# Last steps of a decoder's attention: the last sequence's sums, turn and projection moved ahead of the router, one-hot and count of the sequence before it

## Chip, cores and metric

One Trainium2 chip, one of its cores. The metric is the device time of one execution in microseconds (us); lower is better. Engines are PE (TensorE, matmul), DVE (VectorE), ACT (ScalarE), POOL (GpSimd) and SP (SyncE, which issues most transfers).

## What is computed

One decoder layer on 16 sequences of 256 tokens of 256 numbers: a gated state-space mixer, cross attention with 16 heads, and a mixture of eight experts, each with residual and layer norm. The change touches the end of the attention and the routing in front of the experts:

```python
        out = jnp.einsum('bhqk,bhkd->bhqd', attn, v)
        out = out.transpose(0, 2, 1, 3).reshape(B, N, C)
        return out @ Wo.T + bo
...
        probs = jax.nn.softmax(t @ Wr, axis=-1)
        idx = jnp.argmax(probs, axis=-1)
        pmax = jnp.max(probs, axis=-1)
        onehot = jax.nn.one_hot(idx, E, dtype=jnp.int32)
        pos = jnp.sum(jnp.cumsum(onehot, axis=0) * onehot, axis=-1) - 1
        kept = pos < cap
        flat = idx * cap + jnp.minimum(pos, cap - 1)
...
    x = _layernorm(x + _L0_xattn_ref(x, ctx_1024, ctx_1024, L0_xattn_Wq, L0_xattn_bq, L0_xattn_Wk, L0_xattn_bk, L0_xattn_Wv, L0_xattn_bv, L0_xattn_Wo, L0_xattn_bo), axis=-1)
    x = _layernorm(x + _L0_ffn_ref(x, L0_ffn_Wr, L0_ffn_W1, L0_ffn_W2), axis=-1)
```

The place of a token in its expert is a running count over all tokens, so sequence 15's count needs sequence 14's counts to have been added up.

## The kernel before, in words

Three stages follow each other: the mixer (`mixer_in`), the attention with the routing (`attend`), the experts (`experts`). `attend` runs the sequences in a software pipeline: each engine has its own list of steps in program order, and semaphores tie the lists together. A sequence goes through scores, exponentials, weighted sums, projection, norm, router and the sending of its rows into a table in memory, spread over five steps of the pipeline. After the last full step there are no more sequences to start, and each engine's remaining work is written out by hand, one call per piece. X, Y and Z are the sequences 13, 14 and 15; Y is the second last and Z the last. The order of these calls alone sets the order on each engine.

The pieces, in the order in which one sequence needs them, with the line of the instruction that the profile names:

- `scores_t` (PE, L891) and `exps` (ACT, L1091, eight for a sequence) give the weights `pt`; `weigh` (PE, L906, four for a sequence) sums the values with them into `ps_o`.
- `sums_out` (ACT, L1064) copies half of `ps_o` into `oraw`; `sums_by_query` (PE, L919, once per half of the queries, t = 0 and 1) turns it; `normed` (DVE, L1264 and L1265) divides by the sums into `onrm`. The two halves use the same bank one after the other: the second `sums_by_query` waits for the first `normed`.
- `turn_normed` (PE, L852), `normed_out` (ACT, L1086), `project_out` (PE, L926): the turn and the output projection.
- `residual2` (DVE, L1272 and L1184), `var2` (DVE, L1191, L1279), `rstd2` (POOL, L757), `x2_of` (DVE, L1199, L1202): residual and norm, into `pay`; then `kept_stats` and `kept_var` (DVE, L1184, L1191, L1211).
- `turn_x2` (PE, L852, from `pay`), `x2_out` (ACT, L1097), `router` (PE, L935): the logits.
- `top_of` (DVE, L1217, L1221), `hot_of` (DVE, L1228 to L1234), `count` (PE, L945 to L948), `picked`, `placed`, `slotted`, `sent_to` (DVE, L1238 to L1257): one-hot, count and the row numbers `dest`. `top_off` and `gate_sum` (ACT, L1074, L1080) make the gate's sum, which `slotted` needs.
- POOL sends the rows of `pay` to `dest` (L785, two transfers for a sequence). On POOL the order for Y and Z is: `rstd2` of Z, the sends of Y, the third norm of Z (L767, L771), the sends of Z.

PE's work for Z goes into a bank of its own, `ps_d`; Y's and all routing go through `ps_e`. When the sends of both parities have landed, SP issues the loads of the first expert's rows (L732), and after a barrier the experts start: L1479 turns these rows, L1492 is the first matmul of the hidden layer.

The waits that matter to the change: `turn_x2` waits for `x2_done`, which `x2_of` sets; `sums_by_query` of half 0 waits for `oraw_hi`, which the second `sums_out` sets; `x2_of` of Z waits for POOL's `rstd2`:

```python
            def sums_by_query(j, t):
                if t == 0:
                    pe.wait_ge(s["oraw_hi"], j + 1)
                    if bank(j) is ps_e:
                        need(pe, s["place_done"], j)
                else:
                    pe.wait_ge(s["on_done"], 2 * j + 1)
```

Of the kernel before, what the change touches and what calls it, by code (L numbers as in the profile page):

```python
# [530 lines left out]
def attend(nc, T, PS, sem, c, dram):  # L531
# [53 lines left out]
    s = c["s"]  # L585
# [20 lines left out]
    X, Y, Z = B - 3, B - 2, B - 1  # L606
# [23 lines left out]
    with nc.Block() as block:  # L630
# [178 lines left out]
        def _(pe):  # L809
# [75 lines left out]
            def scores_t(j, p, k):  # L885
                if k == 0:
                    pe.wait_ge(s["m_in"], j * 32 + 32)
                need(pe, s["exp_done"], NP * j + k)
                for t in range(KT):
                    for side, base in enumerate(SIDES):  # L890
                        mm = pe.matmul(ps_a[:, side, t, :], kst[base:base + MR + 1, p, k, t * P:(t + 1) * P],  # L891
                                       qst[base:base + MR + 1, p, k, :], start=True, stop=True, skip_group_check=True)
                mm.then_inc(s["att_mm"], 1)

            def weigh(j, p, g):

                pe.wait_ge(s["exp_done"], NP * j + PV // 2 * (g + 1))
                if g == 0:
                    pe.wait_ge(s["v_out"], j + 1)
                    need(pe, s["oraw_lo"], j)  # L900
                if g == NG4 // 2:
                    need(pe, s["oraw_hi"], j)
                for t in range(KT):
                    for i in range(PV):
                        h = PV * g + i
                        mm = pe.matmul(ps_o[VW * i:VW * (i + 1), g, :], vals[:, p, t, h, :],  # L906
                                       pt[:, h // 2 % 4, h % 2, t, :],
                                       start=(t == 0), stop=(t == KT - 1), skip_group_check=True)
                mm.then_inc(s["pv_mm"], 1)
# [8 lines that stand above are left out]
                for g in range(4):  # L918
                    mm = pe.transpose(bank(j)[:, g * P:(g + 1) * P], oraw[:, g, t * P:(t + 1) * P], eye[:])  # L919
                mm.then_inc(s["ot_mm"], 1)  # L920

            def project_out(j, t):
                if t == 0:
                    pe.wait_ge(s["ont_out"], j + 1)
                for k in range(KD):
                    mm = pe.matmul(bank(j)[:, t * D:(t + 1) * D], ont[:, k, t * P:(t + 1) * P], w["o"][:, k, :],  # L926
                                   start=(k == 0), stop=(k == KD - 1), skip_group_check=True)
                if t == KT - 1:
                    mm.then_inc(s["oproj_mm"], 1)
# [9 lines left out]
            def count(j):  # L939

                pe.wait_ge(s["hot_ready"], j + 1)
                need(pe, s["carry_ready"], j)
                for t in range(KT):
                    here = ps_e[:, t * E:(t + 1) * E]
                    pe.matmul(here, tri[:], hot[:, t, :], start=True, stop=False, skip_group_check=True)  # L945
                    if t:
                        pe.matmul(here, ones_b[:], hot[:, 0, :], start=False, stop=False, skip_group_check=True)
                    mm = pe.matmul(here, ones_b[:], carry[:], start=False, stop=True, skip_group_check=True)  # L948
                mm.then_inc(s["cum_mm"], 1)
# [5 lines left out]
            def turn_x2(j, p):  # L955
                pe.wait_ge(s["x2_done"], j + 1)
                if not isinstance(j, int) or j + 2 < B:
                    pe.wait_ge(s["m_out"], j + 3)
                turn(ps_e, pay[:, p], s["x2t_mm"])
# [66 lines left out]
            scores_t(Z, 1, 6)  # L1026
            weigh(Z, 1, 2)
            scores_t(Z, 1, 7)
            turn_x2(Y, 0)
            weigh(Z, 1, 3)  # L1030
            router(Y)
            sums_by_query(Z, 0)
            sums_by_query(Z, 1)
            count(Y)
            turn_normed(Z)
            project_out(Z, 0)
            project_out(Z, 1)
            turn_x2(Z, 1)
            router(Z)
            count(Z)  # L1040
# [2 lines left out]
        def _(act):  # L1043
# [15 lines left out]
            def sums_out(j, half_of, done):  # L1059

                act.wait_ge(s["pv_mm"], NG4 * j + NG4 // 2 * (half_of + 1))
                need(act, s["ot_mm"], 2 * j)
                two = slice(2 * half_of, 2 * half_of + 2)
                nc.scalar.copy(oraw[:, two].rearrange("p g t -> p (g t)"), ps_o[:, two].rearrange("p g t -> p (g t)")  # L1064
                               ).then_inc(done, 1)
# [6 lines left out]
            def top_off(j):  # L1072
                act.wait_ge(s["top_out"], j + 1)
                nc.scalar.mul(ntop[:], top[:, :, 0], -1.0).then_inc(s["ntop_out"], 1)  # L1074

            def gate_sum(j):
                act.wait_ge(s["ntop_out"], j + 1)
                need(act, s["pay_ready"], j)
                for t in range(KT):
                    op = nc.scalar.activation(el[:, t, :], lg[:, t, :], ACT.Exp, bias=ntop[:, t:t + 1],  # L1080
                                              accum_out=den[:, t:t + 1])
                op.then_inc(s["den_done"], 1)

            def normed_out(j):
                act.wait_ge(s["ont_mm"], j + 1)
                nc.scalar.copy(ont[:].rearrange("p k t -> p (k t)"), bank(j)[:]).then_inc(s["ont_out"], 1)  # L1086

            def exps(j, k):
                act.wait_ge(s["att_mm"], NP * j + k + 1)
                need(act, s["pv_mm"], NG4 * j + k // 2 - 1)  # L1090
                nc.scalar.activation(pt[:, k % 4].rearrange("p s t q -> p (s t q)"),  # L1091
                                     ps_a[:].rearrange("p s t q -> p (s t q)"), ACT.Exp
                                     ).then_inc(s["exp_done"], 1)

            def x2_out(j):
                act.wait_ge(s["x2t_mm"], j + 1)
                nc.scalar.copy(x2t[:].rearrange("p k t -> p (k t)"), ps_e[:]).then_inc(s["x2t_out"], 1)  # L1097
# [60 lines left out]
            exps(Z, 5)  # L1158
            exps(Z, 6)
            exps(Z, 7)  # L1160
            x2_out(Y)
            sums_out(Z, 1, s["oraw_hi"])
            top_off(Y)
            gate_sum(Y)
            normed_out(Z)
            x2_out(Z)
            top_off(Z)
            gate_sum(Z)
# [2 lines left out]
        def _(dve):  # L1171
# [37 lines left out]
            def kept_var(rc, i):  # L1209
                mean_var(rc, st3, mv3, s["stats3"], i)  # L1210
                nc.vector.tensor_scalar(ve3[:], mv3[:, :, 1], EPS / 4, None, ALU.add  # L1211
                                        ).then_inc(s["var3_ready"], 1)

            def top_of(i):
                need(dve, s["ntop_out"], i)
                dve.wait_ge(s["logit_mm"], i + 1)
                nc.vector.tensor_copy(lg[:].rearrange("p t e -> p (t e)"), ps_e[:, 0:KT * E]).then_inc(s["lg_out"], 1)  # L1217
                dve.wait_ge(s["vo_row"], 1)
                dve.wait_ge(s["lg_out"], i + 1)
                for t in range(KT):  # L1220
                    op = nc.vector.max(top[:, t, :], lg[:, t, :])  # L1221
                op.then_inc(s["top_out"], 1)

            def hot_of(rc, i):
                dve.wait_ge(s["vo_row"], 1)
                dve.wait_ge(s["top_out"], i + 1)
                for t in range(KT):
                    op = nc.vector.max_index(where[:, t, :], top[:, t, :], lg[:, t, :])  # L1228
                rc.done(op)
                rc.done(nc.vector.tensor_copy(expert[:], where[:, :, 0]))  # L1230
                for t in range(KT):
                    op = nc.vector.tensor_scalar(hot[:, t, :], c["kinds"][:], expert[:, t:t + 1], None, ALU.is_equal)
                op.then_inc(s["hot_ready"], 1)
                rc.done(nc.vector.tensor_scalar(slot0[:], expert[:], float(CAP), -1.0, ALU.mult, ALU.add))  # L1234
# [125 lines left out]
            x2_of(Y, 0)  # L1360
            kept_stats(Y, 0)
            kept_var(ry, Y)
            top_of(Y)
            hot_of(ry, Y)
            normed(oz, Z, 0)
            normed(oz, Z, 1)
            picked(Y)
            placed(Y)
            slotted(Y, 0)
            sent_to(Y, 0)  # L1370
            residual2(Z)
            var2(oz, Z)
            x2_of(Z, 1)
            kept_stats(Z, 1)
            kept_var(rz, Z)
# [438 lines left out]
```

## Time and profile before

| | |
|---|---|
| median of 3 timed runs | 903.51 us (901.86 to 905.09) |
| the profiled execution | 901.87 us |
| its span | 900.1 us |
| mean granted TensorE clock | 0.934 |
| busy: PE, DVE, ACT, POOL | 89%, 66%, 45%, 39% of the span |

The span runs from the first to the last instruction; the 1.77 us between it and the execution's time lie around the program. The mixer fills the first 200 us or so, the attention the time up to about 635, the experts the rest. All that the change touches lies between 604 and 636 us, where PE is busy about half of the time.

### The profile page before, as it was taken

To read this page: it belongs to the slowest core of one execution; us is meant where nothing else is said; L and a number is where in the kernel's file an instruction comes from. 1 tells how busy PE (TensorE), PEld (TensorE's weight loads), DVE (VectorE), ACT (ScalarE), POOL (GpSimd) and SP (SyncE) were. 2 spreads that over 40 slices of the span, in tenths; PEclk is the share of its full clock that TensorE was granted. 3 is DMA by queue.
4 is the path that set the end of the run, shared out by engine and by line. 5 is a ranking of instruction groups with operands and counts; after the bars stand their busy time and mean duration, and the time that the engine had idled before them with its cause. 6 is when DMAs were issued, how large, how long until landed. Compare 5 with 4: busy or idle time off the path is not lost. (4 is left out here: it accounts for less than half of the span.)

```text
span 900.1 us, 16453 instructions
## 1 busy us (share of the span) xinstructions
PE 797.8 (89%) x5682; PEld 624.4 (69%) x5682; DVE 594.1 (66%) x1452; ACT 402.8 (45%) x644; POOL 349.8 (39%) x288
## 2 busy tenths in 40 slices
PE   8998986888999999999999998885499999999992
PEld 6776764555766666666766666544399999999991
DVE  6889862466677787777787777634266666666652
ACT  5665641135545655545655546451244233423320
POOL 1333341322445545445545533224322355235522
PEclk9999996689999999999999999875599999999997
DMA  4113901445345444545534534130322442244000
GB/s 147 32 48 96 283 26 44 146 135 148 117 144 170 123 145 135 159 122 169 155 116 133 158 98 145 55 108 29 128 95 89 124 127 96 93 127 150 22 29 19
DMA packets 76080, 100.92 MB, mean 112 GB/s; under 512 B 11065, under 2 KB 63522, under 8 KB 76024
## 3 DMA queue, kind: packets, MB, share of 16 engines
q1 hardware_dynamic: 72568, 92.06, 34.2%
q0 software_dynamic: 3456, 8.13, 2.5%
q8 instruction: 32, 0.52, 0.3%
q14 instruction: 24, 0.20, 0.1%
HBM read 65.47 MB, written 35.74 MB: 112 GB/s over the span
## 5 line engine op out<-in xcount | busy, mean ns | idle before, releaser
L1291 DVE TENSOR_REDUCE nmax<-ps_m 128x4 f32<-128x1024 f32 x128 | 156.6, 1223 | 51.1 <-PE ps_m L881 48.7
L1091 ACT ACTIVATE pt<-ps_a 128x1024 f32<-128x1024 f32 x128 | 131.4, 1027 | 103.7 <-PE ps_a L891 102.3
L1559 ACT ACTIVATE hid<-ps_h 128x640 fp32r<-128x640 f32 x64 | 45.1, 705 | 143.9 <-PE ps_h L1492 143.9
L1492 PE MATMUL ps_h<-xt,w_hi 128*128 128x320 f32 x512 | 100.7, 319 | 1.0 <-DVE xt L1574 1.0
L881 PE MATMUL ps_m<-kst,qst 48*128 48x256 f32 x512 | 66.5, 338 | 28.3 <-DVE nmax L1291 22.1
L881 PEld LDWEIGHTS ps_m<-kst,qst 48*128 48x128 f32 x512 | 39.7, 191 | 64.5 <-DVE nmax L1291 32.7
L1609 DVE SCALAR_TENSOR_TENSOR hid<-ps_h,hid 128x640 fp32r<-128x640 f32 x64 | 52.8, 825 | 47.8 <-ACT hid L1559 47.4
L1659 POOL DMA_INDIRECT out_rows<-gated,token x40 | 49.8, 1246 | 88.4 <-issue 88.4
L1492 PEld LDWEIGHTS ps_h<-xt,w_hi 128*128 128x128 f32 x512 | 79.5, 190 | 4.4 <-DVE hid L1609 2.4
L753 POOL TENSOR_TENSOR half<-kq,half 128x512 fp32r<-128x512 f32 x32 | 41.6, 1300 | 103.2 <-ACT half L1057 103.2
L1506 PE MATMUL ps_y<-w,hid 128*128 128x512 f32 x320 | 80.1, 392 | 0.0
L195 POOL TENSOR_TENSOR gated<-xh,sgate 128x512 f32<-128x512 f32 x32 | 41.9, 1311 | 85.2 <-ACT xh L351 85.1
L454 DVE SCALAR_TENSOR_TENSOR conv<-ps_xh,taps,conv 128x510 f32<-128x510 f32 (+2 forms) x96 | 71.7, 747 | 3.4
L906 PE MATMUL ps_o<-pt,vals 128*32 128x256 f32 x1024 | 72.0, 401 | 0.0
L1506 PEld LDWEIGHTS ps_y<-w,hid 128*128 128x128 f32 x320 | 57.7, 189 | 10.3
L844 PE MATMUL ps_d<-w_out_sb,y 128*128 128x256 f32 x240 | 59.3, 392 | 1.1 <-ACT kq L1048 1.0
L1492 PE MATMUL ps_h<-xt,w_lo 128*128 128x320 f32 x256 | 58.7, 310 | 0.0
L785 POOL DMA_INDIRECT rows_dram<-pay,dest x32 | 33.2, 1036 | 64.6 <-DVE dest L1257 55.9
L891 PE MATMUL ps_a<-qst,kst 49*128 49x256 f32 x512 | 54.6, 292 | 2.5 <-ACT pt L1091 2.3
L844 PEld LDWEIGHTS ps_d<-w_out_sb,y 128*128 128x128 f32 x240 | 44.9, 197 | 8.1 <-issue 2.6
L1647 POOL TENSOR_TENSOR w<-gated,w 128x2048 fp32r<-128x2048 f32 x8 | 39.1, 4883 | 23.5 <-ACT w L1548 23.4
L1323 DVE TENSOR_TENSOR r<-ps_d,x2b 128x512 f32<-128x512 f32 x15 | 10.4, 692 | 54.7 <-POOL x2b L749 34.2
(204 smaller groups left out, 1628.0 us busy)
## 6 DMA issues: line engine op xcount, KB each, us to landing
halves_dram<-half SPq DMA_DIRECT2D x64, 256.0 KB, 2.5
gated<-in_w SPq DMA_DIRECT2D x16, 1024.0 KB, 5.2
kst<-halves_dram SPq DMA_DIRECT2D x64, 128.0 KB, 2.6
qst<-halves_dram SPq DMA_DIRECT2D x64, 128.0 KB, 2.9
rows_dram<-blank SPq DMA_DIRECT2D x1, 5160.0 KB, 20.3
gated<-rows_dram SPq DMA_DIRECT2D x7, 645.0 KB, 4.1
x_raw<-in_x_t SPq DMA_DIRECT2D x8, 512.0 KB, 4.1
xres<-in_x SPq DMA_DIRECT2D x16, 256.0 KB, 3.4
```

The lines of the kernel that those rows point to most:

```text
L454: op = nc.vector.scalar_tensor_tensor(out[:, :, late:S], ps[:, :, 0:S - late], taps[:, m, k:k + 1], out[:, :, late:S], ALU.mult, ALU.add)
L844: mm = pe.matmul(ps_d[:, t * D:(t + 1) * D], y[:, m, t * P:(t + 1) * P], w["out"][:, m, :], start=(m == 0), stop=(m == MH - 1), skip_group ...
L881: mm = pe.matmul(ps_m[:, side, t, :], qst[base:base + MR, p, k, t * P:(t + 1) * P], kst[base:base + MR, p, k, :], start=True, stop=True, s ...
L891: mm = pe.matmul(ps_a[:, side, t, :], kst[base:base + MR + 1, p, k, t * P:(t + 1) * P], qst[base:base + MR + 1, p, k, :], start=True, stop ...
L906: mm = pe.matmul(ps_o[VW * i:VW * (i + 1), g, :], vals[:, p, t, h, :], pt[:, h // 2 % 4, h % 2, t, :], start=(t == 0), stop=(t == KT - 1), ...
L1091: nc.scalar.activation(pt[:, k % 4].rearrange("p s t q -> p (s t q)"), ps_a[:].rearrange("p s t q -> p (s t q)"), ACT.Exp).then_inc(s["exp ...
L1291: nc.vector.tensor_reduce(nmax[:, q, :, :, h // 2].rearrange("p t s -> p s t"), ps_m[:], AX.X, ALU.max, negate=True).then_inc(s["max_done" ...
L1492: mm = pe.matmul(ps_h[:, f % 2, c2, 0:HC], w1[a][:, p, k, f * P:(f + 1) * P], xt[:, b, p, k, c2 * HC:(c2 + 1) * HC], start=(n == 0 and k = ...
L1506: pe.matmul(ps_y[:, (p + t) % 2, 0:2 * D], hid[:, HI, f, t * P:(t + 1) * P], w2[:, p, f].rearrange("p a d -> p (a d)"), start=(f == 0), st ...
L1559: nc.scalar.activation(hid[:, HI, f, :].rearrange("p (c n) -> p c n", c=2), ps_h[:, f % 2, :, 0:HC], ACT.Relu).then_inc(s["hid_hi"], 1)
L1609: nc.vector.scalar_tensor_tensor(hid[:, LO, f, :].rearrange("p (c n) -> p c n", c=2), ps_h[:, f % 2, :, 0:HC], 0.0, hid[:, HI, f, :].rearr ...
L1659: nc.gpsimd.indirect_dma_start(out=dram["out"], out_offset=bass.IndirectOffsetOnAxis(ap=token[:, p, t:t + 1], axis=0), in_=new[:, p, t, :] ...
```

## The change

Only the order of calls changes, on three engines; nothing is added or left out. POOL's and SP's lists stay as they are.

```diff
             scores_t(Z, 1, 7)
+            weigh(Z, 1, 3)
             turn_x2(Y, 0)
-            weigh(Z, 1, 3)
+            sums_by_query(Z, 0)
             router(Y)
-            sums_by_query(Z, 0)
             sums_by_query(Z, 1)
-            count(Y)
             turn_normed(Z)
             project_out(Z, 0)
             project_out(Z, 1)
+            count(Y)
             turn_x2(Z, 1)
...
             exps(Z, 7)
+            sums_out(Z, 1, s["oraw_hi"])
             x2_out(Y)
-            sums_out(Z, 1, s["oraw_hi"])
             top_off(Y)
+            normed_out(Z)
             gate_sum(Y)
-            normed_out(Z)
             x2_out(Z)
...
             kept_var(ry, Y)
+            normed(oz, Z, 0)
             top_of(Y)
+            normed(oz, Z, 1)
             hot_of(ry, Y)
-            normed(oz, Z, 0)
-            normed(oz, Z, 1)
+            residual2(Z)
+            var2(oz, Z)
             picked(Y)
             placed(Y)
             slotted(Y, 0)
             sent_to(Y, 0)
-            residual2(Z)
-            var2(oz, Z)
             x2_of(Z, 1)
```

What this does to the instructions of two engines is shown at three places. A row is one instruction (xN: N alike): line, operation, output and inputs, size.

PE, from Y's turn to Z's projection, before:

```order
L891 MATMUL ps_a<-qst,kst 128x256 x4
L852 MATMUL ps_e<-eye,pay 128x128 x4
L906 MATMUL ps_o<-pt,vals 32x256 x8
L935 MATMUL ps_e<-w_r_sb,x2t 128x8 x4
L919 MATMUL ps_d<-eye,oraw 128x128 x8
L945 MATMUL ps_e<-hot,tri_b 128x8
L948 MATMUL ps_e<-carry,ones_b 128x8
L945 MATMUL ps_e<-hot,tri_b 128x8
L947 MATMUL ps_e<-hot,ones_b 128x8
L948 MATMUL ps_e<-carry,ones_b 128x8
L852 MATMUL ps_d<-eye,onrm 128x128 x4
L926 MATMUL ps_d<-w_o_sb,ont 128x256 x4
```

The same place on PE in the changed kernel:

```order
L891 MATMUL ps_a<-qst,kst 128x256 x4
L906 MATMUL ps_o<-pt,vals 32x256 x8
L852 MATMUL ps_e<-eye,pay 128x128 x4
L919 MATMUL ps_d<-eye,oraw 128x128 x4
L935 MATMUL ps_e<-w_r_sb,x2t 128x8 x4
L919 MATMUL ps_d<-eye,oraw 128x128 x4
L852 MATMUL ps_d<-eye,onrm 128x128 x4
L926 MATMUL ps_d<-w_o_sb,ont 128x256 x4
L945 MATMUL ps_e<-hot,tri_b 128x8
L948 MATMUL ps_e<-carry,ones_b 128x8
```

Z's last sums (L906) now stand ahead of Y's turn (L852 from `pay`), Y's router (L935) stands between the two halves of L919, and Y's count (L945 to L948) stands behind Z's projection.

DVE, around Y's logits and Z's division, before:

```order
L1211 TENSOR_SCALAR ve<-mv 128x2
L1217 COPY lg<-ps_e 128x16
L1221 MAX top<-lg 128x8 x2
L1228 MAX_INDEX where<-top,lg 128x8 x2
L1230 CAST expert<-where 128x2
L1232 TENSOR_SCALAR hot<-kinds_sb,expert 128x8 x2
L1234 TENSOR_SCALAR slot<-expert 128x2
L1264 RECIPROCAL rec<-ps_d 128x16
L1265 TENSOR_TENSOR onrm<-ps_d,rec 128x256
```

The same place on DVE in the changed kernel:

```order
L1211 TENSOR_SCALAR ve<-mv 128x2
L1264 RECIPROCAL rec<-ps_d 128x16
L1265 TENSOR_TENSOR onrm<-ps_d,rec 128x256
L1217 COPY lg<-ps_e 128x16
L1221 MAX top<-lg 128x8 x2
L1264 RECIPROCAL rec<-ps_d 128x16
L1265 TENSOR_TENSOR onrm<-ps_d,rec 128x256
L1228 MAX_INDEX where<-top,lg 128x8 x2
```

The first half's division stands ahead of Y's logits, the second behind their maxima, and the search for the index and the one-hot behind both.

DVE, from Z's residual (the `r` there is `r2`) to Z's norm (L1199), before:

```order
L1272 TENSOR_TENSOR r<-ps_d,gated 128x512
L1184 BN_STATS st<-r 128x6 x2
L1191 BN_AGGR mv<-st 128x2 x2
L1279 TENSOR_SCALAR ve<-mv 128x2
L1199 TENSOR_SCALAR pay<-r,mv,ve 128x256 x2
```

The end of the same place on DVE in the changed kernel:

```order
L1279 TENSOR_SCALAR ve<-mv 128x2
L1238 TENSOR_TENSOR sel<-ps_e,hot 128x16
L1240 TENSOR_TENSOR carry<-carry,hot 128x8
L1244 TENSOR_REDUCE place<-sel 128x2
L1246 TENSOR_TENSOR carry<-carry,hot 128x8
L1250 TENSOR_SCALAR over<-place 128x2
L1251 TENSOR_TENSOR slot<-slot,place 128x2
L1253 RECIPROCAL pay<-den 128x2
L1257 TENSOR_TENSOR dest<-slot,over 128x2
L1199 TENSOR_SCALAR pay<-r,mv,ve 128x256 x2
```

The eight instructions that find Y's row numbers now stand between Z's variance (L1279) and Z's norm; they stood ahead of the residual before.

## Rows read from the trace of the kernel before

**Rows 1.** The page: granted TensorE clock in 40 equal slices of 22.5 us, in tenths.
```profile
PEclk9999996689999999999999999875599999999997
```

**Rows 2.** Timeline, PE: start us, us, engine, line, operation, tiles, count, [idle before <-releaser].
```profile
586.55 1.06 PE L935 MATMUL ps_e<-w_r_sb,x2t 128*128 128x8 f32 x8
...
600.72 1.99 PE L926 MATMUL ps_e<-w_o_sb,ont 128*128 128x256 f32 x8
...
603.08 1.07 PE L906 MATMUL ps_o<-pt,vals 128*32 128x256 f32 x16
...
606.47 0.66 PE L852 MATMUL ps_e<-eye,pay 128*128 128x128 f32 x4 [1.70 <-DVE pay L1199]
607.06 1.60 PE L906 MATMUL ps_o<-pt,vals 128*32 128x256 f32 x16
608.59 1.88 PE L935 MATMUL ps_e<-w_r_sb,x2t 128*128 128x8 f32 x8
610.31 1.09 PE L919 MATMUL ps_d<-eye,oraw 128*128 128x128 f32 x4
613.04 1.11 PE L919 MATMUL ps_d<-eye,oraw 128*128 128x128 f32 x4 [1.63 <-DVE onrm L1265]
...
614.97 1.12 PE L852 MATMUL ps_d<-eye,onrm 128*128 128x128 f32 x4 [0.70 <-DVE onrm L1265]
616.76 3.78 PE L926 MATMUL ps_d<-w_o_sb,ont 128*128 128x256 f32 x8 [0.68 <-ACT ont L1086]
...
645.55 1.41 PE L1492 MATMUL ps_h<-xt,w_hi 128*128 128x320 f32 x4 [1.01 <-DVE xt L1574]
```

**Rows 3.** Timeline, ACT, 604 to 617 us.
```profile
604.81 1.02 ACT L1091 ACTIVATE pt<-ps_a 128x1024 f32<-128x1024 f32 x1 [0.59 <-PE ps_a L891]
...
608.71 0.59 ACT L1064 COPY oraw<-ps_o 128x512 f32<-128x512 f32 x1 [0.95 <-PE ps_o L906]
...
616.12 0.59 ACT L1086 COPY ont<-ps_d 128x512 f32<-128x512 f32 x1 [4.08 <-PE ps_d L852]
```

**Rows 4.** Timeline, DVE, 605 to 624 us.
```profile
605.63 0.79 DVE L1199 TENSOR_SCALAR pay<-r,mv,ve 128x256 f32<-128x256 f32 x2 [0.84 <-POOL ve L757]
...
610.57 0.17 DVE L1217 COPY lg<-ps_e 128x16 f32<-128x16 f32 x1 [2.81 <-PE ps_e L935]
...
612.27 0.26 DVE L1264 RECIPROCAL rec<-ps_d 128x16 f32<-128x16 f32 x1
...
614.83 0.16 DVE L1238 TENSOR_TENSOR sel<-ps_e,hot 128x16 f32<-128x16 f32 x1
...
615.49 0.16 DVE L1257 TENSOR_TENSOR dest<-slot,over 128x2 int32<-128x2 f32 x1
620.57 0.69 DVE L1272 TENSOR_TENSOR r<-ps_d,gated 128x512 f32<-128x512 f32 x1 [4.92 <-PE ps_d L926]
...
622.44 0.17 DVE L1279 TENSOR_SCALAR ve<-mv 128x2 f32<-128x2 f32 x1
623.44 0.79 DVE L1199 TENSOR_SCALAR pay<-r,mv,ve 128x256 f32<-128x256 f32 x2 [0.84 <-POOL ve L757]
```

**Rows 5.** Timeline, POOL, 622 to 633 us.
```profile
622.69 0.72 POOL L757 TENSOR_TENSOR ve<-ve,power 128x2 f32<-128x2 f32 x1 [11.17 <-DVE ve L1279]
...
631.90 1.09 POOL L785 DMA_INDIRECT rows_dram<-pay,dest  x1 [2.58 <-DVE dest L1257]
```

**Rows 6.** Waits of SP's queue, 580 to 645 us: us in total, times, longest.
```profile
SPq L729 <- DMA rows_dram<-pay,dest: 6.0, 1, 6.0
```

**Rows 7.** Windows of 1 us: busy us (instructions) of PE, PEld, DVE, ACT, POOL, then PEclk, DMA share, GB/s.
```profile
607.00:608.00 1.00, 1.00 (x16) 0.50 (x16) 0.62 (x4) 0.59 (x1) 0.83 (x1) 0.73 0.27 96
...
647.00:648.00 1.00, 1.00 (x5) 1.00 (x5) 0.00 (x0) 0.00 (x0) 1.00 (x1) 0.50 0.49 188
648.00:649.00 1.00, 1.00 (x8) 1.00 (x7) 0.00 (x0) 0.12 (x1) 1.00 (x1) 0.79 0.00 0
```

**Rows 8.** POOL's power for the second norm, all sequences: duration ns min/median/max.
```profile
L757 POOL TENSOR_TENSOR ve<-ve,power x16: 707/707/728, 240.3 to 622.7; 128x2 f32<-128x2 f32 x16
```

## Prediction

> **What bounds the kernel now.** Over the whole span PE is the busiest engine, but the change lies where it isn't. The clock row of the page comes first [rows 1]: the granted clock is near full from slice to slice, except in two slices early on and in the four from 563 to 652 us (8, 7, 5, 5). That is the end of the attention: no sequence is left to fill PE, and what remains is one chain from engine to engine. There the timelines of each engine are read side by side, and in every row the bracket: what ended the idle time.
>
> Backwards from the end: SP waits 6.0 us for the last rows that POOL sends [rows 6], POOL's first send of Z waits for DVE's row numbers [rows 5], and these come at the end of Z's norm, turn, router and count. The norm waits for POOL's power, that for Z's variance, and Z's residual for Z's projection [rows 4, 5]. So Z's chain ends the stage, and every microsecond that Z's projection ends earlier should move all that follows.
>
> Now the stretch ahead of it, as it is. ACT's last exponential of Z runs from 604.81 for 1.02, to 605.83 [rows 3]. PE could then weigh Z's last heads, but the next in its list is Y's turn, which waits for Y's norm on DVE (605.63 and 0.79: 606.42) [rows 4]. The turn starts at 606.47, the weighing at 607.06, Y's router at 608.59 for 1.88, and only at 610.31 the first half of Z's sums [rows 2]. It ends at 611.40, but DVE has begun Y's logits at 610.57 and takes Z's division at 612.27, right behind the one-hot and without idle time [rows 4]. PE stands 1.63 before the second half, which starts at 613.04 and ends at 614.15; turn and projection follow to 620.54 [rows 2].
>
> **The change, part by part.** The sum follows the new order with the durations of these rows, engine by engine.
>
> *Weighing ahead of Y's turn.* It starts 0.04 behind the last exponential, at 605.87. The clock still was full then; it fell inside the microsecond that begins at 607 (mean 0.73) [rows 7]. So I take the 1.07 of the weighing at full clock, not the 1.60 that this one took half way through the fall [rows 2]: it ends at 606.94. Y's turn then finds its input ready since 606.42, with 0.5 to spare, and takes 0.66 to 607.60. Beside it ACT copies Z's sums, 0.59 [rows 3], from 606.99 to 607.58, and then Y's turned rows, to 608.2.
>
> *First half of Z's sums ahead of Y's router.* It needs the copy and PE: 607.65, plus 1.10 at half clock, 608.75. DVE is free now, so the division (0.26, and 0.42 behind it, 0.71 in all from 612.27 to its end) is done by 609.50. Y's router takes PE from 608.75 for 1.88 to 610.63 and covers the whole division; that is why its stay on Z's path costs nothing new, since it stood on it before as well. The second half runs from 610.63 to 611.73, against 614.15: 2.4 earlier. Rows that follow each other on PE overlap by some 0.1 (606.47 plus 0.66 is past 607.06), which I left out; with it the gain is 2.65.
>
> As a check, by causes: the wait for Y's norm goes (606.47 less 605.87: 0.6), the wait of 1.6 between the halves goes, and the weighing is 0.5 shorter because it comes before the clock's fall. Together 2.7; the first two, 2.2, don't hang on the clock.
>
> *Y's logits and one-hot.* The logits come at 610.7 and with the two maxima take DVE about 0.55, while the second half of Z's sums runs for 1.1: nothing. The index and one-hot go behind the second division, into the 4.92 in which DVE waits for the projection [rows 4]: nothing. ACT's gate sums move behind its copy of Z's turn (0.59, rows 3) into idle time as well.
>
> *Y's count behind Z's projection.* It frees nothing on Z's path, since PE waited 0.70 for the division there anyway [rows 2]. It must be done when DVE asks for it behind Z's variance, about 2.0 after the projection's end (620.54 to 622.61); five matmuls of 8 columns take a fraction of that.
>
> *Y's row numbers between Z's variance and Z's norm.* Eight small DVE instructions, 614.83 to 615.65: 0.82. The norm waits 0.84 for POOL's power there [rows 4], so the block just fits: 0 to 0.1. POOL reads for its power while DVE works beside it now; for the 16 sequences, with DVE mostly at work on maxima beside it, the power took 707 to 728 ns [rows 8], so I take 0.02 and as the bound 0.1.
> The Trainium skill's page GPSIMD Engine Reference, section 1 (Specifications), says more: POOL shares its SBUF interface with VectorE and contends with instructions that read two SBUF inputs. Four of the eight are such; were all of their 0.15 to 0.16 us added to the power, the sum would be 1.9 instead of 2.5. The narrow spread of the rows speaks against it, but the maxima read PSUM and one input, so no row here shows the case itself.
>
> *Sends of Y.* Their row numbers are now ready only when Z's power is, and POOL sends Y's rows right behind that power, as before. If they start 0.8 later, it comes out of the 2.58 that POOL idles before Z's send [rows 5]: nothing.
>
> Everything behind Z's norm is the same in order and moves as one block. The sum is 2.4 to 2.65 less 0.1: **2.5 us**. Bounds: 1.6 if Y's norm comes no later than Z's exponential (then the 0.6 is none) and the weighing is slow in both; 3.0 if the overlaps all count. Against the profiled execution that is 901.87 to 899.4 us; this execution was at the low end of the three timed runs, 1.64 below their median. Against the median 903.51 it gives **901.0 us**, 0.28% less. About 0.3%, or 2.7 us, is what a measurement of this kernel can tell from no change.
>
> **The rivals.**
>
> *A: the clock gives half of it back.* In the experts the first hidden matmuls start at 645.55 at half clock, and the clock rises only within the microsecond from 648 [rows 2, 7]. If the rise stays at its time on the chip's own beat and not with the work, 2.5 us more of PE-bound work run at 1.2 instead of 2.4 GHz, and 1.25 of the gain goes: 902.3 us. For it: PE is without a gap from 645.55, so there the clock alone sets the pace. Against it: one execution can't tell what a rise hangs on, and over several the beat should fall anywhere, so the mean gain stays.
> That the clock's watching runs freely and isn't restarted by a kernel is what the Trainium skill says in TensorE: Matmul & The Clock Gate, Part 1; by that rule A can be true of single executions and not of their median.
>
> *B: the clock holds longer.* PE idles less between 605 and 612 us than before. If the fall therefore comes one stretch later, turn and both halves of the sums run in 0.66 instead of 1.1 and the router in 1.06 (at 586.55) instead of 1.88 [rows 2]: 1.7 more, 899.3 us. If it held to the projection, which took 1.99 for Y and 3.78 for Z [rows 2], 1.8 more again: 897.5. Against it: PE still waits at three places there, and the router moves only 8 columns per matmul; the clock stayed low through it before.
>
> *C: Y's norm is late.* Z's sums still stand behind Y's turn. In this execution the turn's input is 0.5 us earlier than needed; an execution whose Y is more than that behind pays it in full, and with 1.5 later the gain is 1: 902.5.
>
> *D: Y's row numbers hold up Z (slower).* They now stand ahead of Z's norm on DVE and need the count, the one-hot and ACT's gate sum of Y, all moved back. From the point where one of these ends later than Z's variance (about 620.1 in the new order) each us costs one us of Z's norm. By the sum the count ends near 618.5 and the gate sum before it, so 1.6 are to spare; to come out 2.7 slower the block would have to be 6.8 late: 906.2 or more. Nothing in the rows makes that.
>
> **How the numbers follow.** Forecast 0.62 (901.0; its own range 899.4 to 902.6 with bounds and the spread of runs), A 0.14, B 0.13, C 0.07, D 0.04. The range leaves out D and the far ends: 898.6 to 903.3. The forecast lies almost on the bound of 2.7, so 0.47 of its 0.62 share falls on faster (0.29); B adds 0.12, A and C 0.03: faster 0.44. Slower is D with 0.04 and 0.01 for disturbed medians: 0.05. Same is the rest, 0.51.
>
> **What would show it.** Right: between Z's two halves of L919 the router and no idle time; the weighing starts within 0.1 of the last exponential's end; Z's residual about 15 us behind that end became about 12; the norm L1199 of Z waits about 0.84 for POOL as before; the distance from Z's residual to SP's loads unchanged. Wrong: PE waiting at Y's turn with Z's weighing done (C); the eight instructions of Y ending behind POOL's power or waiting for the count (D); a gain in the attention's end that is gone 20 us into the experts (A); Z's projection in about 2 us (B).

## The result, and the profile after

| | before | changed |
|---|---|---|
| median | 904.68 us (8 runs, 901.86 to 907.53) | 898.04 us (8 runs, 897.13 to 899.86) |
| ratio to before, 95% interval | | 0.9930 (0.9914 to 0.9946) |
| the profiled execution, its span | 901.87, 900.1 us | 899.15, 897.4 us |

The change takes 0.7% off, about 6.3 us: more than twice the 2.5 that were forecast, and below the range. The three runs shown ahead of the prediction also lay 1.2 us below the median of all eight.

The spans of the two profiled executions differ by 2.7 us only, because they come to the changed place at different times: ACT's last exponential of Z ends at 605.83 before [rows 3] and at 608.54 after. So everything below is counted from that end. ACT in the changed kernel (start us, us, engine, line, operation, tiles, count, idle time before):

```profile
607.52 1.02 ACT L1091 ACTIVATE pt<-ps_a 128x1024 f32<-128x1024 f32 x1 [0.60 <-PE ps_a L891]
609.81 0.59 ACT L1064 COPY oraw<-ps_o 128x512 f32<-128x512 f32 x1 [1.26 <-PE ps_o L906]
```

PE in the changed kernel, same columns:

```profile
608.60 1.07 PE L906 MATMUL ps_o<-pt,vals 128*32 128x256 f32 x16 [1.12 <-ACT pt L1091]
609.60 0.66 PE L852 MATMUL ps_e<-eye,pay 128*128 128x128 f32 x4
610.45 0.66 PE L919 MATMUL ps_d<-eye,oraw 128*128 128x128 f32 x4 [0.19 <-ACT oraw L1064]
611.22 1.06 PE L935 MATMUL ps_e<-w_r_sb,x2t 128*128 128x8 f32 x8
612.13 0.64 PE L919 MATMUL ps_d<-eye,oraw 128*128 128x128 f32 x4
613.58 0.66 PE L852 MATMUL ps_d<-eye,onrm 128*128 128x128 f32 x4 [0.81 <-DVE onrm L1265]
614.91 1.99 PE L926 MATMUL ps_d<-w_o_sb,ont 128*128 128x256 f32 x8 [0.68 <-ACT ont L1086]
```

The order is as forecast: the weighing starts 0.06 behind the exponential, the copy costs 0.19, the router fills the stretch between the halves without idle time. What is not as forecast is the second column. The halves take 0.66 and 0.64 instead of 1.1, the router 1.06 instead of 1.88, the turn 0.66 instead of 1.12, the projection 1.99 instead of 3.78 [rows 2]. The windows of the changed kernel say why (busy us of PE, PEld, DVE, ACT, POOL, then granted clock, DMA share, GB/s):

```profile
604.00:612.00 8.00, 6.46 (x62) 3.97 (x61) 4.49 (x16) 4.01 (x5) 3.74 (x5) 1.00 0.07 26
612.00:617.00 5.00, 3.52 (x24) 2.66 (x23) 2.18 (x15) 1.36 (x6) 2.21 (x2) 1.00 0.15 52
617.00:621.00 4.00, 0.35 (x3) 0.34 (x3) 3.81 (x19) 0.00 (x0) 0.97 (x2) 0.83 0.01 2
621.00:635.00 14.00, 2.94 (x17) 2.36 (x15) 3.44 (x24) 1.47 (x6) 7.04 (x7) 0.50 0.27 87
```

The clock stays at its upper level (2.4 GHz) until Z's projection is done, and falls only in the stretch after 617, in which PE waits for Z's norm. Before, it fell in the microsecond from 607 [rows 7].

Distances from the end of the last exponential, in us:

| to | before | changed | difference |
|---|---|---|---|
| the end of Z's second half (L919) | 8.32 | 4.23 | -4.1 |
| the start of Z's residual (L1272) | 14.74 | 8.46 | -6.3 |
| SP's loads of the experts' rows (L732) | 29.95 | 23.75 | -6.2 |
| from there to the end of the span | 264.32 | 265.11 | +0.8 |

SP's loads, first in the kernel before, then in the changed one:

```profile
635.78 1.40 SPq L732 DMA_DIRECT2D gated<-rows_dram  x3
632.29 1.40 SPq L732 DMA_DIRECT2D gated<-rows_dram  x3
```

Behind the residual all moved as one block. DVE and POOL there, changed kernel:

```profile
617.00 0.69 DVE L1272 TENSOR_TENSOR r<-ps_d,gated 128x512 f32<-128x512 f32 x1 [2.29 <-issue]
...
618.86 0.17 DVE L1279 TENSOR_SCALAR ve<-mv 128x2 f32<-128x2 f32 x1
619.05 0.17 DVE L1238 TENSOR_TENSOR sel<-ps_e,hot 128x16 f32<-128x16 f32 x1
...
619.72 0.16 DVE L1257 TENSOR_TENSOR dest<-slot,over 128x2 int32<-128x2 f32 x1
619.87 0.74 DVE L1199 TENSOR_SCALAR pay<-r,mv,ve 128x256 f32<-128x256 f32 x2
```

```profile
619.11 0.72 POOL L757 TENSOR_TENSOR ve<-ve,power 128x2 f32<-128x2 f32 x1 [4.90 <-DVE ve L1279]
620.75 1.09 POOL L785 DMA_INDIRECT rows_dram<-pay,dest  x1 [0.92 <-DVE dest L1257]
...
628.39 1.09 POOL L785 DMA_INDIRECT rows_dram<-pay,dest  x1 [1.91 <-DVE dest L1257]
```

Y's eight instructions end as POOL's power ends (619.83), so the block costs 0.04 at most. POOL's first send of Y starts 0.92 behind the power, 0.7 later than before, and its wait ahead of Z's send shrinks from 2.58 [rows 5] to 1.91: there was slack for it.

### The profile page after: what moved, and what is told of

Same layout as the page of the kernel before. It is cut to its first block and busy times, and to the rows that moved or that the text cites. A ratio compares the mean times of both kernels' runs of the same rounds, so it can differ in the third digit from the quotient of the medians.

```text
span 897.4 us, 16453 instructions
## 1 busy us (share of the span) xinstructions
PE 795.6 (89%) x5682; PEld 623.7 (70%) x5682; DVE 593.8 (66%) x1452; ACT 402.5 (45%) x644; POOL 349.8 (39%) x288
## 5 line engine op out<-in xcount | busy, mean ns | idle before, releaser
L906 PE MATMUL ps_o<-pt,vals 128*32 128x256 f32 x1024 | 71.5, 398 | 1.1 <-ACT pt L1091 1.1
```

## The experiments

Two theories. Theory 1: some 2.5 us come from the waits, as forecast, and the rest from a clock that now holds through Z's projection. Theory 2: the order alone is worth it, and the clocks of the two profiles differ by chance. In all tables "to SP" is the distance from the end of Z's last exponential to SP's loads in the profiled execution, and L926 the time of Z's projection there; these two columns are one execution each.

| kernel | ratio to before (95%) | to SP | L926 |
|---|---|---|---|
| before | 1 | 29.95 | 3.78 |
| changed, second profile | 0.9928 (0.9906 to 0.9950) | 23.93 | 1.99 |
| before, waits filled | 0.9958 (0.9942 to 0.9975) | 26.32 | 1.99 |
| before, first wait filled | 0.9976 (0.9959 to 0.9992) | 28.46 | 3.78 |
| before, wait between halves filled | 0.9983 (0.9969 to 0.9996) | 27.83 | 1.99 |
| weighing ahead of the turn only | 0.9994 (0.9974 to 1.0014) | 28.60 | 3.78 |
| all but that | 0.9994 (0.9978 to 1.0010) | 29.17 | 3.78 |
| changed, filled behind the projection | 0.9922 (0.9900 to 0.9944) | 22.87 | 1.99 |
| the same, and in the experts | 0.9899 (0.9876 to 0.9921) | 22.36 | 1.99 |
| before, filled at all these places | 0.9926 (0.9906 to 0.9945) | 25.21 | 1.99 |
| changed, filled earlier too | 0.9858 (0.9830 to 0.9887) | 24.63 | 3.78 |
| the same, and in its last waits | 0.9841 (0.9812 to 0.9869) | 22.43 | 1.99 |

**The changed kernel again.**

> The changed kernel once more, for a second profile. Theory 1 (2.5 us from the waits, some 3.6 from a clock that holds through Z's projection): 6 to 7 us faster than before, the projection in about 2 us, and 23.5 to 24 us from the end of Z's last exponential to SP's loads. Theory 2 (the clock in the first profile was chance): the projection may take 3.8 here, and that stretch 25.5 to 27.5.

Measured: 897.57 against 904.16 us, the projection again 1.99, 23.93 to SP. Two profiles out of two show the clock up, and the changed kernel's runs lie within 4 us, those of before within 7.

**Matmuls without a reader in the waits of the order before.** They multiply two weights into the score bank, which nobody reads any more.

```diff
+def fill(n):
+    for _ in range(n):
+        pe.matmul(ps_m[:, 0, 0, :], w["o"][:, 0, 0:P], w["q"][:, 0, :], start=True, stop=True, ...)
+fill(2)
 turn_x2(Y, 0)
...
 sums_by_query(Z, 0)
+fill(2)
 sums_by_query(Z, 1)
 count(Y)
+fill(1)
 turn_normed(Z)
```

> The order before, with five matmuls of no use put where PE waited: two ahead of Y's turn, two between the halves of Z's sums, one ahead of Z's turn. No wait is taken away. Theory 1 (about 2.5 us of the gain come from the waits that went, the rest from a clock that now stays at 2.4 GHz through Z's projection): 2 to 4 us faster than before, and the clock row at 1.00 until past the projection, which takes about 2 us. Theory 2 (the gain is all order, and the clock's difference between the two profiles is chance): 0 to 1 us slower than before.

Measured: 0.42% faster, 3.8 us (2.3 to 5.2), with no wait of Z's chain taken away. PE in this kernel (L1005 are the fillers):

```profile
602.98 1.13 PE L1005 MATMUL ps_m<-w_q_sb,w_o_sb 128*128 128x256 f32 x4
604.75 0.66 PE L852 MATMUL ps_e<-eye,pay 128*128 128x128 f32 x4 [0.64 <-DVE pay L1207]
...
606.34 1.06 PE L935 MATMUL ps_e<-w_r_sb,x2t 128*128 128x8 f32 x8
607.46 0.66 PE L919 MATMUL ps_d<-eye,oraw 128*128 128x128 f32 x4
...
610.15 0.66 PE L919 MATMUL ps_d<-eye,oraw 128*128 128x128 f32 x4 [1.17 <-DVE onrm L1273]
...
611.61 0.66 PE L852 MATMUL ps_d<-eye,onrm 128*128 128x128 f32 x4 [0.17 <-DVE onrm L1273]
612.94 1.99 PE L926 MATMUL ps_d<-w_o_sb,ont 128*128 128x256 f32 x8 [0.68 <-ACT ont L1094]
```

DVE releases Y's turn and the second half as before, but the router runs in 1.06 instead of 1.88, both halves and Z's turn in 0.66 instead of 1.1, and the projection in 1.99. That is theory 1's clock by itself. From here to the changed order, at the same clock, 26.32 less 23.75 is 2.6 us: the order. By the medians it is 0.28%, 2.5 us.

**One wait filled at a time.** First the one ahead of Y's turn:

```diff
+fill(2)
 turn_x2(Y, 0)
```

> The order before, with two matmuls of no use ahead of Y's turn alone; the wait between the halves stays. If both waits are needed to lose the clock, 2 to 4 us faster than before; if the wait between the halves is enough to lose it, 0 to 1 faster and the projection in 3.8.

Then the one between the halves, with the filler ahead of Z's turn:

```diff
 sums_by_query(Z, 0)
+fill(2)
 sums_by_query(Z, 1)
 count(Y)
+fill(1)
 turn_normed(Z)
```

> The order before, with two matmuls of no use between the halves and one ahead of Z's turn; the wait for Y's norm stays. If the wait for Y's norm is enough to lose the clock, 0 to 1 us faster than before and the projection in 3.8; if not, 2 to 4 faster.

Measured: 0.24% and 0.17% faster, 2.2 and 1.5 us, about half of what both fillings give. Neither forecast came out as it stood: the first kernel has the gain of one branch with the projection of the other, and the second lies between the gains of its two branches. With the first wait filled, the clock held through the halves (0.66 both) and fell behind the wait between them, ahead of the projection:

```profile
610.84 0.66 PE L919 MATMUL ps_d<-eye,oraw 128*128 128x128 f32 x4
613.54 0.66 PE L919 MATMUL ps_d<-eye,oraw 128*128 128x128 f32 x4 [2.04 <-DVE onrm L1271]
616.76 3.78 PE L926 MATMUL ps_d<-w_o_sb,ont 128*128 128x256 f32 x8 [0.68 <-ACT ont L1092]
```

With the others filled, it fell behind the wait for Y's norm and came back just ahead of the projection, since the fillers kept PE at work meanwhile:

```profile
608.83 0.66 PE L852 MATMUL ps_e<-eye,pay 128*128 128x128 f32 x4 [1.70 <-DVE pay L1206]
609.42 1.45 PE L906 MATMUL ps_o<-pt,vals 128*32 128x256 f32 x16
612.53 1.09 PE L919 MATMUL ps_d<-eye,oraw 128*128 128x128 f32 x4
...
618.52 1.99 PE L926 MATMUL ps_d<-w_o_sb,ont 128*128 128x256 f32 x8 [0.67 <-ACT ont L1093]
```

So in these profiles either wait alone is enough to lose the clock, but each costs only the stretch behind it: to SP the two fillings save 1.5 and 2.1 us, together the 3.6 that filling both saves.

**The change in two parts.** First the weighing ahead of Y's turn, and Z's copy ahead of Y's:

```diff
+weigh(Z, 1, 3)
 turn_x2(Y, 0)
-weigh(Z, 1, 3)
...
+sums_out(Z, 1, s["oraw_hi"])
 x2_out(Y)
-sums_out(Z, 1, s["oraw_hi"])
```

> Of the change only the weighing ahead of Y's turn (PE) and Z's copy ahead of Y's (ACT); router, sums, division, count and row numbers as before. By order alone 0.6 us (the wait for Y's norm) to 1.1 faster. Theory 1: PE still waits 1.6 between the halves, so the clock should fall before Z's projection, which takes nearly 3.8: 1 to 2 faster in all. Theory 2: more than half of the whole gain or less, but by shorter waits, with no difference in the clock.

Then all of the change but that:

```diff
 turn_x2(Y, 0)
 weigh(Z, 1, 3)
+sums_by_query(Z, 0)
 router(Y)
-sums_by_query(Z, 0)
 sums_by_query(Z, 1)
-count(Y)
 turn_normed(Z)
 project_out(Z, 0)
 project_out(Z, 1)
+count(Y)
```

with DVE's list and ACT's gate sums as in the change.

> All of the change but the weighing ahead of Y's turn and Z's copy ahead of Y's. By order alone 1.6 us (the wait between the halves) faster. Theory 1: PE waits for Y's norm as before but not between the halves; if that is enough to hold the clock, 4 to 5 faster and Z's projection in 2 us, if not, 1.6 faster and the projection in 3.8. Theory 2: about 1.6 with the projection at any clock, or near 5 with no part of it in the clock.

Measured: 0.9994 both, no gain that can be told; theory 1 had 1 to 2 us and, with the clock lost, 1.6. The profiled executions are 1.35 and 0.8 us shorter to SP, within the intervals. Each part leaves one wait, and in its profile each loses the clock behind it. In the first, PE waits 2.35 between the halves, 0.7 longer than before; in the second 1.70 ahead of the turn:

```profile
610.52 0.66 PE L919 MATMUL ps_d<-eye,oraw 128*128 128x128 f32 x4 [2.35 <-DVE onrm L1265]
613.78 3.78 PE L926 MATMUL ps_d<-w_o_sb,ont 128*128 128x256 f32 x8 [0.68 <-ACT ont L1086]
```

```profile
607.33 0.88 PE L852 MATMUL ps_e<-eye,pay 128*128 128x128 f32 x4 [1.70 <-DVE pay L1199]
608.14 1.94 PE L906 MATMUL ps_o<-pt,vals 128*32 128x256 f32 x16
610.77 1.11 PE L919 MATMUL ps_d<-eye,oraw 128*128 128x128 f32 x4 [0.70 <-ACT oraw L1064]
613.25 1.09 PE L919 MATMUL ps_d<-eye,oraw 128*128 128x128 f32 x4
```

The second misses my 1.6 by order alone for a reason that the sum could have shown: with the router moved away and the weighing directly ahead of the halves, nothing covers ACT's copy, and PE waits 0.70 for it. In the full change Y's turn covers it (0.19 is left). The parts need each other twice, for the copy and for the clock.

**Fillers behind the projection, and in the experts.**

```diff
 count(Y)
+fill(6)
 turn_x2(Z, 1)
+fill(1)
 router(Z)
+fill(3)
 count(Z)
+fill(16)
```

> The changed order, with matmuls of no use behind Z's projection: 6 ahead of Z's turn, 1 ahead of its router, 3 ahead of its count, 16 behind it. Theory 1: the clock stays up, Z's turn and router take 0.7 and 1.06 instead of 1.1 and 1.88, and the first hidden matmuls may find a full clock: 1.3 to 4 us faster than the changed kernel, so 8 to 10.5 faster than before. Theory 2: the same as the changed kernel, 6 to 7 faster than before.

Measured: 0.78% faster than before, 7.1 us, 0.08% from the changed kernel, which the intervals don't separate. That is below theory 1's 8 to 10.5 and next to what theory 2 gave; but Z's turn and router took 0.66 and 1.06 as theory 1 had it, and the distance to SP is 0.9 shorter. The clock was down from 620 to 623, behind Z's router, and fell again in PE's wait between the turns of the experts' first rows, so the first hidden matmuls ran at half of it:

```profile
636.32 0.66 PE L1488 MATMUL ps_t<-eye,gated 128*128 128x128 f32 x2 [3.88 <-DVE xt L1583]
```

So the next kernel has 7, 1, 4 and 16, and fillers in the experts:

```diff
 for i in range(TURNS):
     turn_rows(0, 0, i)
+    for _ in range((0, 7, 1)[i]):
+        pe.matmul(ps_y[:, 1, 0:2 * P], eye[:], rows[:, 0, 0, 0:2 * P], start=True, stop=True, ...)
```

> The changed order with matmuls of no use in the waits of PE behind Z's projection (7, 1, 4 and 16) and, new, in the experts between the turns of the first rows and the hidden layer (7 and 1). The clock should be at 2.4 GHz when the first hidden matmul starts. Theory 1: 2 to 3 us faster than with the fillers in the attention alone, so 9 to 10.5 faster than before. Theory 2: 6 to 7 faster than before, as the changed kernel.

Measured: 1.01% faster than before; the stretch from SP's loads to the end is 262.77 instead of 265.11, 2.3 less. The same fillers in the order before, with those of the first experiment:

```diff
+fill(2)
 turn_x2(Y, 0)
...
 sums_by_query(Z, 0)
+fill(2)
 sums_by_query(Z, 1)
 count(Y)
+fill(1)
 turn_normed(Z)
 project_out(Z, 0)
 project_out(Z, 1)
+fill(7)
 turn_x2(Z, 1)
...
```

> The order before with all fillers: two ahead of Y's turn, two between the halves of Z's sums, one ahead of Z's turn, and behind Z's projection and in the experts the same as in the changed order with fillers. The clock should be the same in both orders then, and what is left between them is the order alone. Theory 1: 2.2 to 2.8 us slower than the changed order with the same fillers, so 6.3 to 7 faster than before. Theory 2 (the order is worth 6): 3 to 4 faster than before.

Measured: 0.74% faster than before, 0.27% or 2.4 us behind the changed order with the same fillers; 25.21 less 22.36 is 2.85 in the profiles. That is the order's own worth a second time, at a clock that is full in both; here the profiles show it, since the two intervals overlap.

**Fillers ahead of the changed place.** The profiles of before and after show two more stretches at half clock in the 45 us ahead (some 7 and 10 us long before, 13 and 3.5 after). Six fillers go into the last full step, into `ps_d`, two ahead of X's turn, and two and one among Z's first scores:

```diff
+FILL_AT = {2: 2, 4: 1, 7: 1, 8: 2}
...
 for h in range(NH):
+    if isinstance(n, int) and n == B and h in FILL_AT:
+        fill(FILL_AT[h], ps_d[:, 0:D])
...
+fill(2)
 turn_x2(X, 1)
...
 scores_t(Z, 1, 0)
+fill(2)
 scores_t(Z, 1, 1)
 count(X)
+fill(1)
 scores_t(Z, 1, 2)
```

> The changed order with fillers, and more of them in PE's waits of the 45 us ahead, where the profiles show two more stretches at half clock (about 7 to 13 us and 3.5 us long): six in the last full step, five in the written-out steps up to Z's scores. Theory 1: part of the 5 us that these stretches cost comes back, 1 to 3 us faster than without them, so 10 to 12 faster than before. Theory 2: nothing.

Measured: 1.42% faster than before, 0.41% or 3.7 us from the kernel without them, more than the 1 to 3 forecast. But its profile holds a surprise for theory 1: this is the changed order, and the projection took 3.78.

```profile
608.08 0.63 PE L919 MATMUL ps_d<-eye,oraw 128*128 128x128 f32 x4
609.52 0.94 PE L852 MATMUL ps_d<-eye,onrm 128*128 128x128 f32 x4 [0.81 <-DVE onrm L1280]
611.14 3.78 PE L926 MATMUL ps_d<-w_o_sb,ont 128*128 128x256 f32 x8 [0.68 <-ACT ont L1101]
```

The window of that turn (same columns as above) has a mean clock of 0.87:

```profile
609.00:610.00 1.00, 0.48 (x3) 0.48 (x4) 0.93 (x7) 0.08 (x1) 1.00 (x1) 0.87 0.00 0
```

The clock fell inside the turn. Five profiles have the changed order with no filler between Z's last scores and its projection; in four the clock held through the projection, in this one it didn't. So the changed order doesn't hold the clock by itself, though it seems to make that likelier. The last run fills what waits it has left:

```diff
+fill(2)
 weigh(Z, 1, 3)
...
 sums_by_query(Z, 1)
+fill(1)
 turn_normed(Z)
+fill(1)
 project_out(Z, 0)
```

> As the kernel with the earlier fillers, with four more in the waits that the changed order has left: two ahead of Z's last weighing, one ahead of Z's turn, one ahead of Z's projection. In the profile of the one before, the clock fell inside the turn and the projection took 3.78 us in the changed order too. Theory 1 in the form 'the changed order makes it likelier that the clock holds, but doesn't hold it by itself': the projection takes about 2 us, and the median is 1 to 2 faster than without these four, so 13 to 14 faster than before. If the clock falls for another reason: no difference and the projection still in 3.8.

Measured: 1.59% faster than before (889.28 us, against 904.81), with the projection in 1.99. The step from the kernel before it is 0.17%, inside the intervals; the profile shows the clock up, and the page's clock row has no dip left behind the start of the attention but the one of the last slice, which before has too [rows 1]:

```profile
PEclk9999996789999999999999999999999999999997
```

This has the lowest median here and is faster than both kernels that the change compares.

## Why the prediction was wrong

The prediction's largest chance, 0.51, was for a change too small to tell (under 2.7 us); 6.3 is past that. What it said of the order held: 2.4 to 2.65 less 0.1 by the sum, 2.6 and 2.85 in the two pairs of profiles at equal clock, 2.5 and 2.4 in their medians. That the totals agree is in part luck. The sum, at half clock, had the first half 2.7 earlier and the second 0.25 farther behind it; at full clock (the filled order before against the changed order) the first half starts 1.4 earlier and the second 1.0 closer behind it. The rest is as forecast, point by point: the weighing's start, the copy under Y's turn, the division under Y's router, logits, one-hot and count at no cost, the row numbers in the gap of POOL's power, the sends of Y out of POOL's slack, the block behind Z's norm. Each stands in the rows of after.

The step that failed is the clock that the sum carried along: "plus 1.10 at half clock", the router "for 1.88", and turn and projection as they were before. I took the weighing out of the clock's fall, and then left the fall where it was. But what PE did ahead of the fall was what the change altered: the waits of 1.70 and 1.63 went. The two halves, the router, the turn and the projection measured 5.0 us together, against 9.0 in the sum; the filled order before gains 3.8 us by the clock alone.

Rival B had it, priced at 899.3 us, and 897.5 if the clock held to the projection; measured 898.04. Its price leaves out Z's turn, which took 0.66 instead of 1.12. It got a chance of 0.13 for a reason that doesn't hold: "the clock stayed low through it before". That PE stays at a low clock once it is low says little about whether it falls. The three waits that remain are 1.12, 0.81 and 0.68 long, and the clock held over them in both profiles of the changed kernel, while it fell behind each of the waits of 1.70, 2.04 and 2.35 above. Length alone doesn't decide: it fell behind 1.12 and 0.81 in the one profile above, and 13 us ahead of the changed place, in the changed kernel itself, behind 1.12 and 0.91 (PE, then the window with the fall):

```profile
593.89 0.50 PE L891 MATMUL ps_a<-qst,kst 49*128 49x256 f32 x4 [1.12 <-ACT pt L1091]
...
595.51 0.62 PE L891 MATMUL ps_a<-qst,kst 49*128 49x256 f32 x4 [0.91 <-ACT pt L1091]
```

```profile
595.00:596.00 1.00, 0.49 (x4) 0.33 (x4) 0.36 (x4) 1.00 (x5) 0.00 (x0) 0.87 1.09 351
```

What else decides isn't shown.

Whether rival A was there in part isn't shown. In this pair of profiles the first hidden matmuls start 3.5 us earlier (642.06 instead of 645.55) and the clock rose inside the microsecond from 646 (mean 0.53) instead of that from 648 (0.79, rows 7), only some 1.5 us earlier; of the 6.2 us, 0.8 were lost again:

```profile
642.06 1.41 PE L1492 MATMUL ps_h<-xt,w_hi 128*128 128x320 f32 x4 [1.01 <-DVE xt L1574]
```

```profile
646.00:647.00 1.00, 1.00 (x6) 1.00 (x5) 0.63 (x1) 0.34 (x1) 1.00 (x1) 0.53 0.00 0
```

But the stretch from SP's loads to the end is 264.3 to 265.4 us in the four profiles of the order before that have no fillers in the experts, and 264.9 to 265.5 in the three of the changed order, so one pair can't tell 0.8 from chance. The fillers in the experts bring it to 262.8 in either order. C and D did not occur: Y's norm was in time with 0.5 to spare, and the count was done when DVE asked.

In TensorE: Matmul & The Clock Gate, Part 1, the Trainium skill says that the throttled state is the default and activity releases it; the filled order before agrees, 3.8 us faster with work that nobody reads.

POOL's power took 0.72 us beside Y's row numbers, as before, and these took 0.15 to 0.18 each. So the contention on the SBUF interface that POOL shares with VectorE, which the Trainium skill names in GPSIMD Engine Reference, section 1 (Specifications), for instructions with two SBUF inputs, isn't seen here in a size that matters.

## What to carry to other kernels

Where a trace shows an engine's granted clock falling behind its waits, a removed wait can be worth more than its length: read the granted clock beside the waits, and sum a new order once at each of the two levels. Two parts whose gain couldn't be told alone (0.9994 both) gave 0.7% together, since each left one gap that was enough to lose the clock. In a chain with short waits, matmuls that nobody reads are a cheap test of whether the clock is the cause, and here they were also a gain of their own.

## What was not expected of the hardware

Five fillers in the order before made it 3.8 us faster though no wait of the chain went. The change of order and all fillers together (the last kernel) take 1.59%, some 14 us, off the kernel before, of which the order is about 2.5. Waits of about 1 us lost the clock at one place and not at another, in one execution of one kernel. What tells an execution of the changed order in which the clock holds from one in which it falls wasn't settled.
